# Block weights, shared products and block offsets of a gated mixture-of-experts kernel

**Profiler page.** The page is one execution under the profiler, slowest core; times in us unless marked ns, Lnnn a source line. Parts: engine busy times, 40 slices in busy tenths (PEclk is TensorE's granted clock), DMA queues, the critical chain, the costliest instruction groups (busy, mean ns, idle before and its releaser), DMA issues.

```text
span 131.5 us, 2289 instructions
## 1 busy us (share of the span) xinstructions
PE 91.5 (70%) x631; PEld 75.8 (58%) x631; DVE 52.2 (40%) x190; ACT 46.5 (35%) x115; POOL 41.5 (32%) x69
## 2 busy tenths in 40 slices
PE   5989969989999589376929487787766566850000
PEld 5977849854544389375829386676665565830000
DVE  0684278663980444032502222233423142210083
ACT  2256469727802335122412233332313041320070
POOL 7571005202057877730000004243222222265000
PEclk9999999999999999999986999999999999995555
DMA  2940000310005983767460737666566456001573
GB/s 70 258 159 0 5 0 2 106 54 2 0 9 137 336 320 70 258 181 249 152 214 0 186 140 202 203 218 248 188 203 189 174 158 201 20 20 60 148 212 119
DMA packets 11085, 17.99 MB, mean 137 GB/s; under 512 B 1345, under 2 KB 7490, under 8 KB 11074
## 3 DMA queue, kind: packets, MB, share of 16 engines
q1 hardware_dynamic: 7904, 14.71, 34.7%
q0 software_dynamic: 1024, 2.10, 5.9%
q10 hardware_dynamic: 2146, 1.05, 2.9%
HBM read 15.76 MB, written 2.10 MB: 136 GB/s over the span
## 4 chain that ended last, share of the span: by engine, by line
PE 52%; DMA 32%; ACT 5%; issue 4%; DVE 3%; POOLq 1%; POOL 1%; SPq 0%; DVEq 0%; ACTq 0%
DMA w<-in_w_all 28%; PE bank L422 12%; PE bank L430 10%; PE bank L287 8%; PE bank L337 5%; PE bank L343 5%; PE bank L282 3%; DMA y_pairs<-y_scratch 2%; PE bank L308 2%; DMA y_scratch<-y_sb,pair_row 2%; PE bank L330 2%; PE bank L319 1%; DVE res L780 1%; DVE res L776 1%; PE bank L413 1%
## 5 line engine op out<-in xcount | busy, mean ns | idle before, releaser
L422 PE MATMUL bank<-xgT,w 128*128 x184 | 27.1, 292 | 20.3 <-DMA w<-in_w_all 19.2
L422 PEld LDWEIGHTS bank<-xgT,w 128*128 128x128 f32 x184 | 23.1, 197 | 24.5 <-issue 24.4
L753 DVE TENSOR_TENSOR h_pre<-bank,small 128x512 f32<-128x512 f32 x23 | 15.9, 691 | 40.5 <-PE bank L422 40.5
L842 POOL DMA_INDIRECT y_scratch<-y_sb,pair_row x16 | 15.7, 981 | 47.5 <-ACT y_sb L545 44.4
L430 PE MATMUL bank<-h,w 128*128 128x128 f32 x184 | 24.7, 278 | 0.0
L541 ACT ACTIVATE h<-h_pre 128x512 f32<-128x512 f32 x23 | 14.5, 630 | 26.6 <-DVE h_pre L753 26.6
L430 PEld LDWEIGHTS bank<-h,w 128*128 128x128 f32 x184 | 22.9, 195 | 0.0
L836 POOL DMA_INDIRECT xg<-x2n_scratch,token_row x16 | 15.4, 962 | 9.4 <-DVE token_row L723 4.9
L287 PE MATMUL bank<-ident 128*128 128x128 f32 x82 | 12.7, 316 | 1.6 <-POOL ident L792 1.6
L287 PEld LDWEIGHTS bank<-ident 128*128 128x128 f32 x82 | 11.9, 229 | 1.6 <-POOL ident L792 1.6
L536 ACT ACTIVATE xgT<-bank 128x128 f32<-128x128 f32 x16 | 4.4, 276 | 23.7 <-PE bank L413 23.5
(11 more groups left out here) (121 smaller groups left out, 93.6 us busy)
## 6 DMA issues: line engine op xcount, KB each, us to landing
w<-in_w_all SPq DMA_DIRECT2D x23, 512.0 KB, 3.7
ctx_sb<-in_ctx_in ACTq DMA_DIRECT2D x2, 256.0 KB, 4.4
x_sb<-in_x SPq DMA_DIRECT2D x2, 256.0 KB, 4.3
shared_w<-in_w_all SPq DMA_DIRECT2D x1, 512.0 KB, 3.2
y_pairs<-y_scratch SPq DMA_DIRECT2D x4, 128.0 KB, 3.3
y_pairs<-y_scratch ACTq DMA_DIRECT2D x4, 128.0 KB, 3.8
out<-res SPq DMA_DIRECT2D x4, 128.0 KB, 1.8
x2n_scratch<-x2n SPq DMA_DIRECT2D x1, 256.0 KB, 2.3
```

Source lines behind the costliest of these rows:

```text
L422: last = nc.tensor.matmul(ps_f[j % 2][:, c * P:(c + 1) * P], w[:, j % WEIGHTS, c * P:(c + 1) * P], xgT[:, bass.ds(o, P)], start=True, stop ...
L753: nc.vector.tensor_tensor(h_pre[:, j % 3, :].rearrange("p (c s) -> p c s", c=C), ps_f[j % 2][:, :].rearrange("p (c s) -> p c s", c=C), bia ...
L842: nc.gpsimd.indirect_dma_start(out=y_dram[:, :], out_offset=bass.IndirectOffsetOnAxis(ap=pair_row[:, t:t + 1].bitcast(U32), axis=0), in_=y ...
```

**Timings so far.**

| | before |
|---|---|
| time, median of 3 | 132.69 us |
| profiled execution: its time / its span | 133.26 us / 131.5 us |
| TensorE (PE) busy, share of the span | 91.5 us, 70% |
| VectorE (DVE) / ScalarE (ACT) / GpSimd (POOL) busy | 52.2 / 46.5 / 41.5 us |
| chain that ended last: PE / DMA | 52% / 32%, of it `DMA w<-in_w_all` 28% |
| first and last product of the block stage, by the chain | start 46.17 us, end 116.57 us |
| last arithmetic at the end, by the chain | 125.09 to 129.28 us |
| granted clock of PE, 64 to 68 / 68 to 72 / 72 to 76 us | 0.97 / 0.60 / 1.00 |
| DMA of the whole span | 17.99 MB, 137 GB/s |
| `w<-in_w_all` | 23 transfers of 512 KB |

**Computes.**

```python
x = x + tanh(g_xattn[0]) * attention(layernorm(x), ctx, ctx, masks)
n = layernorm(x).reshape(1024, 128)
shared = new_gelu(n @ Wfc_s + bfc_s) @ Wproj_s + bproj_s          # 128 -> 512 -> 128
probs = softmax(n @ Wr)                                           # 8 experts
topk_p, topk_i = top_k(probs, 2)
gate = zeros((1024, 8)); gate[token, topk_i] = topk_p / sum(topk_p)
routed = 0
for e in range(8):
    h = new_gelu(n @ Wfc[e] + bfc[e]) @ Wproj[e] + bproj[e]
    routed = routed + h * gate[:, e:e + 1]
x = x + tanh(g_ffn[0]) * (shared + routed)
```

**Modification.** The weights have ten buffers for four, so the load of block j waits for the second product of block j - 10 and not of block j - 4. The shared expert's second product has the hidden features as its stationary operand, so tokens come out on partitions, and its eviction and transposes back are gone; its bias comes from one product of its own and is added to the residual first (`x2b`). The first half of these products stays ahead of the blocks, where units 4 to 7 now follow it; the second half runs behind the last block. The blocks' offsets are computed with the block's number on partitions, so that a row of 24 x 8 elements becomes one of 8, and are read from one column. The constants COLS and the semaphores' names change with it and are left out here.

```diff
 FILL = 8
-WEIGHTS = 4
+WEIGHTS = 10
 AHEAD = 3
...
         pair_codes = sb("pair_codes", [P, PAIRS], F16)
-        block_start = sb("block_start", [P, COLS])
+        block_start = sb("block_start", [P, 1])
         expert_id = sb("expert_id", [P, E])
...
         tile_code = sb("tile_code", [P, TILES, PAIRS], F16)
-        ended = sb("ended", [P, COLS, E])
-        ended_unused = sb("ended_unused", [P, COLS, E])
-        expert_of = sb("expert_of", [P, COLS])
-        skipped = sb("skipped", [P, COLS])
-        begin_f = sb("begin_f", [P, COLS])
-        begin = sb("begin", [P, COLS], I32)
-        w_row = sb("w_row", [P, COLS], I32)
-        b_offset = sb("b_offset", [P, COLS], I32)
+        ended = sb("ended", [P, E])
+        ended_unused = sb("ended_unused", [P, E])
+        expert_of = sb("expert_of", [P, 1])
+        skipped = sb("skipped", [P, 1])
+        minus_begin = sb("minus_begin", [P, 1])
+        begin = sb("begin", [P, 1], I32)
+        w_row = sb("w_row", [P, 1], I32)
+        b_offset = sb("b_offset", [P, 1], I32)
         pair_row = sb("pair_row", [P, TILES], I32)
...
         hid = sb("hid", [P, UNITS, N])
-        sharedT = sb("sharedT", [P, HALVES, N])
+        x2b = sb("x2b", [P, B, D])
         base = sb("base", [P, B, D])
...
         ps_back = bank[4][:, 0:P]
+        ps_bias = bank[1][:, 0:D]
         ps_fill = bank[3]
...
             for j in range(BLOCKS):
-                row = nc.sync.value_load(w_row[0:1, j:j + 1], min_val=1, max_val=E)
+                row = nc.sync.value_load(w_row[j:j + 1, 0:1], min_val=1, max_val=E)
                 at_least(sp, yT_ps, j - WEIGHTS + 1)
...
-            def shared_product(u):
-                i, c = divmod(u, C)
-                pe.wait_ge(hid_ready, u + 1)
-                nc.tensor.matmul(ps_shared[i][:, :], shared_w[:, HID + c * P:HID + (c + 1) * P], hid[:, u, :],
-                                 start=(c == 0), stop=(c == C - 1)).then_inc(shared_ps, 1)
-
-            def shared_back(i):
-                pe.wait_ge(sharedT_ready, i + 1)
+            def shared_products(i):
+                pe.wait_ge(hid_ready, C * (i + 1))
+                if i == 1:
+                    pe.wait_ge(x2b_ready, HALVES)
                 for j in range(BH):
-                    last = nc.tensor.transpose(ps_shared[i][:, j * P:(j + 1) * P], sharedT[:, i, j * P:(j + 1) * P], ident[:, :])
-                last.then_inc(base_ps, 1)
+                    for c in range(C):
+                        last = nc.tensor.matmul(ps_shared[i][:, j * D:(j + 1) * D], hid[:, i * C + c, j * P:(j + 1) * P],
+                                                shared_w[:, HID + c * D:HID + (c + 1) * D], start=(c == 0), stop=(c == C - 1))
+                last.then_inc(shared_ps, 1)
...
             pe.wait_ge(shared_w_in, 16)
-            for u in range(4):
+            for u in range(2):
                 unit(u)
...
             last.then_inc(rank_ps, 1)
-            for u in range(4, UNITS):
+            for u in range(2, C):
                 unit(u)
+            nc.tensor.matmul(ps_bias, shared_bias[:, C:C + 1].to_broadcast([P, P]), ident[:, :], start=True, stop=True).then_inc(bias_ps, 1)
...
             last.then_inc(table_ps, 1)
-            for u in range(UNITS):
-                shared_product(u)
-            for i in range(HALVES):
-                shared_back(i)
+            shared_products(0)
+            for u in range(C, UNITS):
+                unit(u)
...
             def first_product(j):
-                o = nc.tensor.value_load(begin[0:1, j:j + 1], min_val=0, max_val=SLOTS)
+                o = nc.tensor.value_load(begin[j:j + 1, 0:1], min_val=0, max_val=SLOTS)
                 pe.wait_ge(w_in[j % WEIGHTS], 16 * (j // WEIGHTS + 1))
...
                     results_back(s - 3 - LAG)
+            shared_products(1)
...
-            def shared_result(i):
-                act.wait_ge(shared_ps, C * (i + 1))
-                nc.scalar.activation(sharedT[:, i, :], ps_shared[i][:, :], ACT.Identity, bias=shared_bias[:, C:C + 1]).then_inc(sharedT_ready, 1)
-
-            for u in range(3):
+            for u in range(2):
                 gelu_unit(u)
             top_tanhs(1)
-            for u in range(3, UNITS):
+            for u in range(2, UNITS):
                 gelu_unit(u)
-            for i in range(HALVES):
-                shared_result(i)
...
             nc.vector.scalar_tensor_tensor(unused[:, :], padded[:, :], TO_BLOCK, counts[:, :], ALU.subtract, ALU.subtract)
-            chain(nc.vector.tensor_tensor(ended[:, :, :], block_start[:, :].rearrange("p (j e) -> p j e", e=1).to_broadcast([P, COLS, E]),
-                                          ends[:, :].rearrange("p (j e) -> p j e", j=1).to_broadcast([P, COLS, E]), ALU.is_ge))
-            nc.vector.tensor_tensor(ended_unused[:, :, :], ended[:, :, :],
-                                    unused[:, :].rearrange("p (j e) -> p j e", j=1).to_broadcast([P, COLS, E]), ALU.mult)
-            chain(nc.vector.tensor_reduce(expert_of[:, :], ended[:, :, :], AX_X, ALU.add))
-            chain(nc.vector.tensor_reduce(skipped[:, :], ended_unused[:, :, :], AX_X, ALU.add))
-            chain(nc.vector.tensor_scalar(expert_of[:, :], expert_of[:, :], float(E - 1), 1.0, ALU.min, ALU.add))
-            chain(nc.vector.tensor_tensor(begin_f[:, :], block_start[:, :], skipped[:, :], ALU.subtract))
-            nc.vector.tensor_copy(w_row[:, :], expert_of[:, :])
-            nc.vector.tensor_scalar(b_offset[:, :], expert_of[:, :], float(C + 1), None, ALU.mult)
-            nc.vector.tensor_scalar(begin[:, :], begin_f[:, :], float(SLOTS), None, ALU.min).then_inc(offsets_ready, 1)
+            chain(nc.vector.tensor_scalar(ended[:, :], ends[:, :], block_start[:, 0:1], None, ALU.is_le))
+            nc.vector.tensor_tensor(ended_unused[:, :], ended[:, :], unused[:, :], ALU.mult)
+            chain(nc.vector.tensor_reduce(expert_of[:, :], ended[:, :], AX_X, ALU.add))
+            chain(nc.vector.tensor_reduce(skipped[:, :], ended_unused[:, :], AX_X, ALU.add))
+            nc.vector.tensor_scalar(w_row[:, :], expert_of[:, :], float(E - 1), 1.0, ALU.min, ALU.add)
+            chain(nc.vector.tensor_scalar(minus_begin[:, :], skipped[:, :], block_start[:, 0:1], -float(SLOTS), ALU.subtract, ALU.max))
+            nc.vector.tensor_scalar(b_offset[:, :], expert_of[:, :], float(E - 1), float(C + 1), ALU.min, ALU.mult)
+            nc.vector.tensor_scalar(begin[:, :], minus_begin[:, :], -1.0, None, ALU.mult).then_inc(offsets_ready, 1)
+
+
+            dve.wait_ge(bias_ps, 1)
+            for i in range(HALVES):
+                nc.vector.scalar_tensor_tensor(half(x2b, i), ps_bias.rearrange("p (b d) -> p b d", b=1).to_broadcast([P, BH, D]), g_tanh[:, 1:2],
+                                               half(x2, i), ALU.mult, ALU.add).then_inc(x2b_ready, 1)
             def shared_base(i):
-                dve.wait_ge(base_ps, i + 1)
-                nc.vector.scalar_tensor_tensor(half_flat(base, i), ps_shared[i][:, :], g_tanh[:, 1:2], half_flat(x2, i),
+                dve.wait_ge(shared_ps, i + 1)
+                dve.wait_ge(x2b_ready, i + 1)
+                nc.vector.scalar_tensor_tensor(half_flat(base, i), ps_shared[i][:, :], g_tanh[:, 1:2], half_flat(x2b, i),
                                                ALU.mult, ALU.add).then_inc(base_ready, 1)
-            for i in range(HALVES):
-                shared_base(i)
+            shared_base(0)
             offset = {}
             def biased(j):
-                o = offset[j] = nc.vector.value_load(b_offset[0:1, j:j + 1], min_val=C + 1, max_val=E * (C + 1))
+                o = offset[j] = nc.vector.value_load(b_offset[j:j + 1, 0:1], min_val=0, max_val=(E - 1) * (C + 1))
                 dve.wait_ge(f_ps, j + 1)
                 nc.vector.tensor_tensor(h_pre[:, j % 3, :].rearrange("p (c s) -> p c s", c=C), ps_f[j % 2][:, :].rearrange("p (c s) -> p c s", c=C),
-                                        biasT[:, bass.ds(o, C)].rearrange("p (c s) -> p c s", s=1).to_broadcast([P, C, P]),
+                                        biasT[:, bass.ds(o + (C + 1), C)].rearrange("p (c s) -> p c s", s=1).to_broadcast([P, C, P]),
                                         ALU.add).then_inc(h_pre_ready, 1)
             def result(j):
-                o = nc.vector.value_load(begin[0:1, j:j + 1], min_val=0, max_val=SLOTS)
+                o = nc.vector.value_load(begin[j:j + 1, 0:1], min_val=0, max_val=SLOTS)
                 dve.wait_ge(yT_ps, j + 1)
                 at_least(dve, yT_ready, j)
-                nc.vector.tensor_tensor(yT[:, bass.ds(o, P)], ps_y[j % 2], biasT[:, bass.ds(offset[j] + C, 1)].to_broadcast([P, P]),
+                nc.vector.tensor_tensor(yT[:, bass.ds(o, P)], ps_y[j % 2], biasT[:, bass.ds(offset[j] + (2 * C + 1), 1)].to_broadcast([P, P]),
                                         ALU.add).then_inc(yT_ready, 1)
...
+            shared_base(1)
             dve.wait_ge(gates_ready, 1)
...
```

(5 more changed lines are left out.)

**Outcome.** Faster: a run takes 18.7% less time than it did.

With the change the kernel took 108.68 us (median of 4 runs, 106.96 to 111.23); before, it took 133.43 us in the same comparison (median of 4, 131.26 to 134.41). The ratio is 0.8126, with a 95% interval from 0.7916 to 0.8336: faster. It is taken from the runs within 1.5% of each kernel's fastest (107.24 us against 131.98 us), as the others ran longer, those of after at a lower mean clock of TensorE. The profiled execution after took 106.96 us, its span is 104.9 us.

The account below looks back on a forecast made before the run. The prediction took TensorE to be held up by late-released expert weights in the block stage. It summed 19 + 1 + 1.3 plus about 1.5 us to 22.7 us off 132.69, so 110 us, range 107 to 115 us.

Parts of the forecast that it names:

- The waits come from the late release of the loads, not from a slow memory: In the block stage, each load waits for the second product of four blocks earlier, then needs 3.69 us.
- All of the 19.2 us go: Before the blocks' first products: with ten buffers the stream runs ahead, so nearly all 19.2 us of weight waits go.
- About 1.5 us of restarts go with them: In the block stage: TensorE's restarts after waits go too, about 1.5 us.
- The stream of weights needs 1.75 us for a block: In the block stage: about 300 GB/s for weights, 1.75 us per 524 KB block, against TensorE's about 2.0 us.
- The first product starts 1.3 us earlier, since work leaves TensorE between the table and the blocks: Ahead of the blocks: 3.5 + 3.54 us replace about 8.4 us, so the first product starts some 1.3 us earlier.
- The shorter offset arithmetic saves 1 us but isn't the later one: Ahead of the first load: shorter offset arithmetic saves about 1 us, and that load must then not be the later one.
- The half put behind the blocks costs nothing: After the blocks: some 3.5 us of shared products run during about 8 us of last scatter and read back, costing nothing.
- The drop of the clock near 70 us goes with the wait ahead of it: In the block stage: the short clock drop near 70 us, after a weight wait, goes too, about 1 us.
- The rival, that the longer stream delays the gathers: In the block stage: delayed gathers keep TensorE waiting as now, time 132 us; chance of within 2% put at 0.03.
- The rival's other half, a stream that stays near 170 GB/s: In the block stage: weights hold only about 170 GB/s, time 132 us; chance of within 2% put at 0.03.

**Why the prediction was right.**

It named 110 us with a range of 107 to 115 us; measured were 108.68 us, from 133.43 us. The cause of the gain is that each block's weights are loaded earlier: with ten weight buffers alone, and nothing else changed, the kernel took 109.71 us against 133.38 us (fastest runs 109.34 and 129.26 us), and with four buffers and all the rest of the change 130.44 us (fastest 129.63 us). The terms of its sum, 19 + 1 + 1.3 + 1.5, make 22.8 us and not the 22.7 us that it states, which changes nothing in the 110 us.

**The waits come from the late release of the loads, not from a slow memory: right.** The prediction had each load wait for the second product of four blocks earlier. With four buffers a load was thus released one step, 1.9 us, before its first use and landed after 3.5 to 3.7 us; TensorE sat idle 19.2 us for it before and 15.4 us with all the rest of the change. With five buffers (3.8 us ahead) the idle was 5.4 us, with six (5.7 us) 0.4 us, with ten none, and with ten buffers as the only change none either. As the fall from four to six comes with landings that grew (a median of 3.5 to 4.4 us), a faster transfer can't be the cause.

**All of the 19.2 us go: right. About 1.5 us of restarts go with them: mis-sized.** The block stage went from 70.4 to 46.1 us, 24.3 us less, where idle, restarts and clock had been put at about 21.5 us. A first product that starts after a wait took 1.15 us in the chain, one that follows at once 0.89 us. Two steps of before, from its timeline (start us, us, idle before), show the same on the whole step:

```profile
54.90 1.15 PE L422 MATMUL bank<-xgT,w 128*128 x8 [2.09 <-DMA w<-in_w_all]
57.83 1.15 PE L422 MATMUL bank<-xgT,w 128*128 x8 [0.77 <-DMA w<-in_w_all]
```

They lie 2.93 us apart, 0.77 us of it idle, which leaves 2.16 us where a step without a wait takes 1.9 us. At 0.26 us for each of the 16 waits of before that is 4.2 us, not 1.5 us. The step at the lower clock cost 1.4 us more than at the full one, where the prediction had 1 us; its chain:

```profile
68.29 2.07 PE bank L422 x8
70.36 0.21 PE bank L413
70.57 1.25 PE bank L430 x8
```

Together, 19.2 + 4.2 + 1.4 = 24.8 us, these cover the 24.3 us.

**The stream of weights needs 1.75 us for a block: mis-sized, without effect.** It was worked out as an estimate of 300 GB/s from the first four loads, which shared the DMA engines with gathers. With the gathers nearly done, the core moved 409 GB/s from 60 to 64 us in after, which makes 1.3 us for a block of 524 KB. TensorE's 1.9 us for a step bound the stage by either figure. The Trainium skill, on its page "DMA: Bandwidth & Descriptors", section "Where 436 GB/s comes from", puts the ceiling of the ports into SBUF at 435 GB/s, and the trace agrees, with 409 GB/s just under it. The same section has a limit of about 358 GB/s for a core's reads from HBM as the one that binds; the 409 GB/s measured here, on one core, lie above it, and the measurement decides.

**The first product starts 1.3 us earlier, since work leaves TensorE between the table and the blocks: the forecast step that missed.** It started 2.4 us earlier, but most of that has another source, which the prediction didn't see. Before, the rank products, which count the tokens of each expert, stood behind four shared units in TensorE's order while the chosen experts were ready, and VectorE waited 1.9 us for them (timeline of before):

```profile
31.87 0.23 DVE L698 TENSOR_TENSOR prod<-bank,lower 128x64 f32<-128x64 f32 x1 [1.90 <-PE bank L394]
```

After, only two units stand ahead, the time from the end of the last logits (the router's product) to VectorE's first operation on the ranks fell from 3.79 to 2.37 us, and with the four units put back it was 3.79 us again. The step between the table's end and the first product gave only 0.74 us (10.05 to 9.31 us), not 1.3 us. The work itself shrank as forecast, from 8.4 to 7.1 us. What ate the rest stands in the chain of after:

```profile
38.11 3.45 PE bank L337 x8
...
41.58 0.69 ACT hid L512
42.27 0.17 ACT xgT L529
42.44 0.14 issue
42.58 0.32 PE bank L411
```

Units 4 to 7 now end just before the blocks, so the gelu of the last one stands on ScalarE ahead of the eviction of the first gathered tile, and TensorE waits 0.93 us for it, against 0.46 us for the same eviction before. From the end of TensorE's last shared instruction to the first block product it took 1.66 us before and 2.20 us after, which is the missing 0.5 us. The shared products also grew a little in their new form, 3.66 us for a half against 6.96 us for both. The last 0.3 us of the 2.4 is only that TensorE's front ran a little earlier in this execution. With the ten buffers alone, where the front is as before, the first block product also came earlier, at 45.43 us; but from the last logits to it 18.1 us passed there and before, and 15.9 us after. So about 2.2 us of the front's gain belong to the change.

**The shorter offset arithmetic saves 1 us but isn't the later one: right.** From the comparison of the blocks' starts with the ends to the last offset VectorE took 2.5 us before and 1.25 us after (35.18 to 36.43 us). The first load was issued at 37.4 us in place of 40.3 us, so the loads didn't become the later one. In neither trace did TensorE wait for weights before the first block; the last wait ahead of it ended with the eviction of a gathered tile. No run tried the offsets alone, so that they cost nothing either way is argued from these two traces.

**The half put behind the blocks costs nothing: right.** Timeline of after, behind the last block (start us, us, engine, line, operation, idle before and its releaser):

```profile
90.45 3.80 PE L346 MATMUL bank<-shared_w,hid 128*128 128x128 f32 x32
...
94.29 0.75 DVE L738 SCALAR_TENSOR_TENSOR base<-bank,g_tanh,x2b 128x512 f32<-128x512 f32 x1 [4.08 <-PE bank L346]
95.26 1.92 SPq L271 DMA_DIRECT2D y_pairs<-y_scratch  x4
...
98.53 0.61 DVE L773 SCALAR_TENSOR_TENSOR res<-y_pairs,gates,base 128x128 f32<-128x128 f32 x2 [3.49 <-DMA y_pairs<-y_scratch]
```

The base is ready at 95.04 us, and VectorE then still waits 3.49 us for the results to be read back. The end of the kernel, behind the last tile of results transposed, took 15.0 us, as before (14.9 us).

**The drop of the clock near 70 us goes with the wait ahead of it: not borne out as a rule.** It is absent in the profiled execution after. But with the ten buffers alone, where no wait for weights is left, the granted clock fell too, to 0.72 from 44 to 50 us, at the start of the blocks, and two of the four executions after ran at a mean clock of 0.929 and 0.924 where the profiled one had 0.967. So that microsecond was read as part of the waits without ground, and that the profiled execution after has no drop in its blocks is in part luck.

**The rival, that the longer stream delays the gathers: the mechanism is there, without its price.** The median landing of a gather rose from 3.9 to 5.9 us, the longest from 5.7 to 7.1 us. The Trainium skill, on the page "DMA: Bandwidth & Descriptors", section "Queues, rings and completion order", states that each DMA engine takes turns between its queues a whole packet at a time; a gather then has to pass between packets of weights, and the longer landing agrees. TensorE's products were not held up, but it was close at the start: the fourth tile landed at 45.73 us and its transpose began at 45.77 us. The gathers' issues follow each other every 1.25 us and a step takes 1.9 us, so from there on the tiles gain time. The rival's other half, a stream that stays near 170 GB/s, did not come about: in windows of 4 us from 44 to 68 us the core moved 382 to 409 GB/s.

**What to carry to other kernels.**

For a stream of loads into rotating buffers, count from the code how many steps lie between the release of a buffer and its next use, multiply by the step's time without waits, and compare with the landing time under overlap. Here a lead under the median landing left waits, and a lead of 5.7 us, above the median of 4.4 us and about as long as the longest of the loads concerned, left next to none; no run shows whether the median alone would do. One more step in the lead (five buffers for four) took off 10 us of the stage's waits and two took 15 of the 15.4 us; buffers beyond that brought nothing measurable. Also look at what stands in an in-order engine's queue ahead of the one instruction that other engines wait for: two shared units too many ahead of the rank products cost 1.4 us, and a gelu newly placed ahead of an eviction gave 0.5 us of that kind back.

**What the runs showed of the hardware that had not been expected.**

TensorE's granted clock fell from full (2.4 GHz) to half (1.2 GHz) within the work in some executions of several kernels, at different places. The figures are means over the windows named, so 0.60 is part half and part full. In the kernel before it was 0.60 from 68 to 72 us; with ten buffers alone 0.72 from 44 to 50 us; with four buffers and the rest of the change 0.50 from 28 to 32 us and again 0.58 from 48 to 52 us; in the first run of the kernel with four units ahead of the rank products 0.57 from 28 to 36 us, in its second 0.58 from 36 to 40 us. What stood ahead differed: a wait of 2.5 us for weights at 68 us, a wait of 2.6 us for VectorE at 34 us, but with ten buffers alone only waits of 0.5 and 0.8 us, and the four buffers' first drop came after one of 0.5 us; waits of 0.5 and 0.8 us stand at the same places in the kernel before, where the clock stayed full from 24 to 64 us. So no one wait of these kernels explains the drops, and their cause stays open. The price can be read from the runs of the kernel after, whose mean clock over the span was 0.967 in two (106.96 and 107.52 us) and 0.929 and 0.924 in the others (109.84 and 111.23 us): 2.6 to 4.0 us above the mean of the first two. Everything in the change but the buffers gave no more than that, so times alone can't show what it is worth.
